# Routing weights spread over the rows by a DMA from DRAM instead of by TensorE passes, with the activation in place in five PSUM banks

### Which function is being tuned?

```python
def _L0_ffn_ref(x, router_w, router_b, w1, b1, w2, b2, sw1, sb1, sw2, sb2):
    E, K, H = (64, 8, 32)
    ES, HS = (2, 256)
    probs = softmax(xf @ router_w + router_b, axis=-1)
    tw, ti = top_k(probs, K)
    tw = tw / sum(tw)
    # each of the 64 experts, on every token, weighted by cw (0 if not chosen)
    h = silu(xf @ W1 + B1) @ W2 + B2
    routed += cw[:, None] * h
    shared = sum over the 2 shared experts of silu(xf @ W1 + B1) @ W2 + B2
    return routed + shared

x = x + layernorm(attention(layernorm(x)))
x = x + layernorm(ffn(layernorm(x)))
```

### What was edited?

Each batch's 64 x 512 routing weights are copied from PSUM to SBUF (`weight_rows`), stored to DRAM, and loaded back sixteen times, once per routed chunk, as 4 rows each repeated over 32 partitions (`wide`, 256 KB per load). VectorE multiplies by `wide` instead of by a PSUM bank. The spreading pass, its constant matrix, and the load and copy of that matrix go. The five PSUM banks all become `ps_hidden`; for routed chunks ScalarE's Silu writes back into its own bank, and an up projection waits for the multiplication five chunks earlier. The store and the loads of all batches but the first are issued from ScalarE's queue, a load nine slots into the batch before; those of the first batch are issued by SyncE. The router's steps move one to three slots earlier.

```diff
@@ buffers
-    w1_hi, w1_lo, w2_hi, w2_lo, spread = over(
+    WIDE_EARLY = 4
+    w1_hi, w1_lo, w2_hi, w2_lo, wide_first = over(
...
-        ("spread", [P, EC * P], F32R))
+        ("wide_first", [P, WIDE_EARLY, S], F32))
+    wide_rest, = over(at_sum, ("wide_rest", [P, EC - WIDE_EARLY, S], F32))
...
-    ps_hidden = half_bank[0:2]
-    ps_weight = half_bank[2:4] + [ps_sum[:]]
+    ps_hidden = half_bank + [ps_sum[:]]
+    HIDDEN = len(ps_hidden)
@@ tables of the router's slots
-                 "logits": -2, "shift": -1, "exp": 0, "top": 2, "match": 3, "pick": 4, "weigh": 5,
-                 "turn_weights": 8, "copy": 9}
+                 "logits": -3, "shift": -2, "exp": -1, "top": 1, "match": 2, "pick": 2, "weigh": 3,
+                 "turn_weights": 5, "copy": 5, "store": 7}
...
+    WIDE_AT, WIDE_FIRST = 9, 12
...
+    def wide_source(b, k):
+
+        return weight_dram[b.const, EPC * k:EPC * k + EPC, :].unsqueeze(1).to_broadcast([EPC, EH, S])
@@ SyncE
+        def store_first_rows():
+            sp.wait_ge(rows_copied, 1)
+            sp.dma_start(weight_dram[0, :, :], weight_rows[0:NE, :]).then_inc(rows_stored, 16)
+            sp.wait_ge(rows_stored, 16)
+            for k in range(EC):
+                if k == WIDE_EARLY:
+                    sp.wait_ge(sums_done, ALL // 2)
+                if k == 2 * WIDE_EARLY:
+                    sp.wait_ge(o_low, NB * PAIRS)
+                sp.dma_start(wide(k), wide_source(Batch(0), k)).then_inc(wide_loaded[k], 16)
@@ ScalarE
         def activate(b, c):
             g = chunk(b, c)
             act.wait_ge(up_done, g + 1)
-            if c < EC:
-                if g >= HIDDEN:
-                    act.wait_ge(weighted, routed_until(g - HIDDEN))
-                dst = hidden[:, g % HIDDEN, :]
-            else:
+            bank = ps_hidden[g % HIDDEN]
+            dst = bank
+            if c >= EC:
                 act.wait_ge(gated_lo_done, g - GATED + 1)
                 dst = gated[:, g % GATED, :]
-            nc.scalar.activation(dst, ps_hidden[c % 2], ACT.Silu, bias=bias_cols[:, c:c + 1]).then_inc(activated, 1)
+            nc.scalar.activation(dst, bank, ACT.Silu, bias=bias_cols[:, c:c + 1]).then_inc(activated, 1)
+
+        def store_rows(c):
+            act.wait_ge(rows_copied, c.const + 1)
+            act.dma_start(weight_dram[c.const, :, :], weight_rows[0:NE, :]).then_inc(rows_stored, 16)
+
+        def load_wide(c, k):
+
+            act.wait_ge(rows_stored, 16 * (c.const + 1))
+            act.wait_ge(weighted, EC * (c.const - 1) + k + 1)
+            act.dma_start(wide(k), wide_source(c, k)).then_inc(wide_loaded[k], 16)
@@ VectorE
+            nc.vector.tensor_copy(weight_rows[0:NE, :], ps_prep[0:NE, :]).then_inc(rows_copied, 1)
...
-            nc.vector.tensor_tensor(gated[:, g % GATED, :], hidden[:, g % HIDDEN, :], ps_weight[c % 3], ALU.mult).then_inc(weighted, 1)
+            dve.wait_ge(wide_loaded[c], 16 * (b.const + 1))
+            nc.vector.tensor_tensor(gated[:, g % GATED, :], ps_hidden[g % HIDDEN], wide(c), ALU.mult).then_inc(weighted, 1)
@@ TensorE
         def up(b, c):
-
+            g = chunk(b, c)
             if c == 0:
                 pe.wait_ge(split_dve, b.nth(1, 1))
-                pe.wait_ge(route_dve, b.nth(ROUTE, ROUTE))
-            if c < EC:
-                if b.has(EC, max(c - 2, 0)):
-                    pe.wait_ge(weighted, b.nth(EC, max(c - 2, 0)))
-                mm(ps_weight[c % 3], spread[:, c * P:(c + 1) * P], weight_t[b.parity][:], start=True, stop=True)
-            if b.has(CHUNKS, c - 1):
-                pe.wait_ge(activated, b.nth(CHUNKS, c - 1))
+            if g >= HIDDEN and (g - HIDDEN) % CHUNKS < EC:
+                pe.wait_ge(weighted, routed_until(g - HIDDEN))
+            elif g >= HIDDEN:
+                pe.wait_ge(activated, g - HIDDEN + 1)
             cols = slice(c * P, (c + 1) * P)
-            out = ps_hidden[c % 2]
+            out = ps_hidden[g % HIDDEN]
```

More of the change, by code:

```diff
@@ L42, in has, with layer_program @@
         return self.const * per_batch + k > 0
-def layer_program(nc, ctx, args, x1_dram, out):
+def layer_program(nc, ctx, args, x1_dram, weight_dram, out):
     (x, Wq, Wk, Wv, Wo, qA, qB, kA, kB, vA, vB, oA, oB, router_w, router_b,
-     w1, b1, w2, b2, sw1, sb1, sw2, sb2, cos_t, sin_t, ident_d, sel_d, sel_m_d, one_hot_d, low_rows_d, spread_d) = args
+     w1, b1, w2, b2, sw1, sb1, sw2, sb2, cos_t, sin_t, ident_d, sel_d, sel_m_d, one_hot_d, low_rows_d) = args
     NB, S, D = x.shape
@@ L63, in layer_program @@
     ROUND_LAG = 2
-    HIDDEN, GATED, SPLITS = 3, 5, 8
+    GATED, SPLITS = 5, 8
     assert D == P and S == 512 and NB % 2 == 0 and NB >= 4
@@ L104, in layer_program @@
     v_sb.append(sb("v_sb1", [P, TT, NKV * HD]))
+    at_sum = next_tensor()
     probs_sum = sb("probs_sum", [P, 2, 2, S])
@@ L153, in layer_program @@
         ("w2_lo", [P, CHUNKS * D], F32R),
-        ("spread", [P, EC * P], F32R))
-    hidden, gated, gated_hi, gated_lo = over(
+        ("wide_first", [P, WIDE_EARLY, S], F32))
+    wide_rest, = over(at_sum, ("wide_rest", [P, EC - WIDE_EARLY, S], F32))
+    gated, gated_hi, gated_lo = over(
         at_block1,
-        ("hidden", [P, HIDDEN, S], F32),
         ("gated", [P, GATED, S], F32),
@@ L160, in layer_program @@
         ("gated_lo", [P, SPLITS, S], F32R))
-    assert (HIDDEN + GATED + 2 * SPLITS) * S * 4 <= at_wqkv - at_block1
+    assert (GATED + 2 * SPLITS) * S * 4 <= at_wqkv - at_block1
     w1_sb, = over(at_wqkv, ("w1_sb", [P, CHUNKS * P], F32))
     w2_sb, = over(at_work, ("w2_sb", [P, CHUNKS * D], F32))
-    spread_raw, = over(at_v0, ("spread_raw", [P, EC * P], F32))
     xe_t, xe_hi0, xe_hi1, xe_lo0, xe_lo1, weight_t0 = over(
@@ L183, in layer_program @@
         ("xe_again", [P, TT, D], F32))
-    out_sb, = over(at_v0, ("out_sb", [P, TT, D], F32))
+    out_sb, weight_rows = over(
+        at_v0,
+        ("out_sb", [P, TT, D], F32),
+        ("weight_rows", [P, S], F32))
     xe_hi, xe_lo, weight_t = [xe_hi0, xe_hi1], [xe_lo0, xe_lo1], [weight_t0, weight_t1]
@@ L281, in layer_program @@
     loaded_w2 = sem("loaded_w2")
-    loaded_spread = sem("loaded_spread")
     set_pe2 = sem("set_pe2")
@@ L298, in layer_program @@
     weight_ready = sem("weight_ready")
+    rows_copied = sem("rows_copied")
+    rows_stored = sem("rows_stored")
+    wide_loaded = [sem(f"wide_loaded{k}") for k in range(EC)]
     up_done = sem("up_done")
@@ L383, in lora_of @@
         return 0 if o < 8 else 1 if o < 10 else 2
-    ROUTER_AT = {"rstd": -15, "stats": -14, "norm0": -11, "norm1": -10, "norm2": -9, "norm3": -8, "turn": -5, "split": -4,
-                 "logits": -2, "shift": -1, "exp": 0, "top": 2, "match": 3, "pick": 4, "weigh": 5,
-                 "turn_weights": 8, "copy": 9}
-    ROUTER_FIRST = {"rstd": 0, "stats": 0, "norm0": 1, "norm1": 1, "norm2": 1, "norm3": 2, "turn": 3, "split": 4,
-                    "logits": 5, "shift": 6, "exp": 7, "top": 8, "match": 8, "pick": 9, "weigh": 9,
-                    "turn_weights": 11, "copy": 12}
+    ROUTER_AT = {"rstd": -15, "stats": -14, "norm0": -11, "norm1": -10, "norm2": -9, "norm3": -8, "turn": -6, "split": -5,
+                 "logits": -3, "shift": -2, "exp": -1, "top": 1, "match": 2, "pick": 2, "weigh": 3,
+                 "turn_weights": 5, "copy": 5, "store": 7}
+    ROUTER_FIRST = {"rstd": 0, "stats": 0, "norm0": 0, "norm1": 0, "norm2": 1, "norm3": 1, "turn": 2, "split": 3,
+                    "logits": 4, "shift": 4, "exp": 5, "top": 6, "match": 6, "pick": 7, "weigh": 7,
+                    "turn_weights": 8, "copy": 9, "store": 10}
+    WIDE_AT, WIDE_FIRST = 9, 12
     Y_COPIED, Y_TURN, Y_STATS, Y_NORM, Y_SUM = 0, 3, 5, 8, 13
@@ L394, in layer_program @@
     ROUTE = 8
-    A_BIAS, A_BIAS_SPLIT, A_W1_SPLIT, A_SPREAD_COPY, A_W2_SPLIT = 1, 2, 3, 8, 9
+    A_BIAS, A_BIAS_SPLIT, A_W1_SPLIT, A_W2_SPLIT = 1, 2, 3, 9
     A_STATS, A_NORM, A_TURN, A_LOGITS, A_SHIFT, A_PICK, A_TURN_W = 10, 11, 12, 12, 13, 14, 15
     PIECES = CHUNKS * P // 512
-    SET_DVE = 4 + 4 * PIECES
+    SET_DVE = 3 + 4 * PIECES
     x_tiles = x.rearrange("b (t p) d -> p (b t) d", p=P)
@@ L426, in chunk, with wide @@
         return b.const * CHUNKS + c
+    def wide(k):
+        return wide_first[:, k, :] if k < WIDE_EARLY else wide_rest[:, k - WIDE_EARLY, :]
+    def wide_source(b, k):
+        return weight_dram[b.const, EPC * k:EPC * k + EPC, :].unsqueeze(1).to_broadcast([EPC, EH, S])
     def routed_until(g):
@@ L488, in load_experts @@
             sp.dma_start(w2_sb[:, EC * D:CHUNKS * D].rearrange("p (c d) -> p c d", d=D), sw2.rearrange("e (c h) d -> h (e c) d", h=P)).then_inc(loaded_w2, 16)
-        def load_spread():
-            sp.wait_ge(pv_done, ALL - PERIODS)
-            sp.dma_start(spread_raw[:], spread_d).then_inc(loaded_spread, 16)
+        def store_first_rows():
[8 more added lines that the diff above has]
+                sp.dma_start(wide(k), wide_source(Batch(0), k)).then_inc(wide_loaded[k], 16)
```

(45 more changed lines are left out.)

### What did one profiled run look like?

The page is one execution under the profiler, slowest core; times in us unless marked ns, Lnnn a source line. Parts: engine busy times, 40 slices in busy tenths (PEclk is TensorE's granted clock), DMA queues, the critical chain, the costliest instruction groups (busy, mean ns, idle before and its releaser), DMA issues.

```text
span 2507.1 us, 35794 instructions
## 1 busy us (share of the span) xinstructions
PE 2349.9 (94%) x13182; PEld 1389.6 (55%) x13182; DVE 1650.0 (66%) x2803; ACT 1265.3 (50%) x1787; POOL 1832.5 (73%) x1350
## 2 busy tenths in 40 slices
PE   7799999999999999999999999999987899999998
PEld 5444544545454544545454545445444777877776
DVE  3666666665757566666657575666685677887775
ACT  1344444444444444444444444444444677777776
POOL 2476777777787777777776877677676577887887
PEclk7899999999999999999999999999999899999999
DMA  1000000000000000000000000000100000000000
GB/s 58 5 1 9 7 8 13 1 13 1 13 1 14 1 14 13 1 13 1 13 1 13 1 13 1 14 9 1 46 27 17 13 26 26 26 13 26 26 22 22
DMA packets 59417, 34.18 MB, mean 14 GB/s; under 512 B 4022, under 2 KB 58340, under 8 KB 58988
## 3 DMA queue, kind: packets, MB, share of 16 engines
q1 hardware_dynamic: 57452, 30.55, 4.3%
q10 hardware_dynamic: 1792, 1.36, 0.2%
HBM read 23.51 MB, written 8.39 MB: 13 GB/s over the span
## 4 chain that ended last, share of the span: by engine, by line
PE 65%; DVE 15%; POOL 7%; issue 7%; ACT 5%; DMA 0%; DVEq 0%; POOLq 0%; SPq 0%; ACTq 0%
PE ps_out L1287 11%; DVE neg_max L892 8%; PE ps_pair L1269 5%; PE ps_pair L1246 4%; ACT probs L665 4%; PE ps_pair L1275 3%; PE ps_pair L1271 3%; PE ps_pair L1273 3%; POOL probs_sum L572 3%; PE ps_pair L1368 3%; PE ps_pair L1370 3%; PE ps_pair L1369 3%; PE ps_prep L1230 2%; PE ps_prep L1223 2%; PE ps_sum L1299 2%
## 5 line engine op out<-in xcount | busy, mean ns | idle before, releaser
L892 DVE TENSOR_REDUCE neg_max<-ps_pair 128x2 f32<-128x1024 f32 x512 | 601.7, 1219 | 174.8 <-PE ps_pair L1246 174.8
L665 ACT ACTIVATE probs<-ps_pair 128x1024 f32<-128x1024 f32 x512 | 502.3, 1028 | 215.4 <-PE ps_pair L1275 213.3
L590 POOL TENSOR_TENSOR gated_lo<-gated,gated_hi 128x512 fp32r<-128x512 f32 x320 | 417.0, 1323 | 113.3 <-ACT gated_hi L720 106.7
L1287 PE MATMUL ps_out<-probs,v_sb 128*64 128x512 f32 x2048 | 497.3, 606 | 0.0
L572 POOL TENSOR_TENSOR probs_sum<-probs_sum,probs 128x1024 f32<-128x1024 f32 x128 | 304.5, 2379 | 214.3 <-ACT probs L665 214.3
L568 POOL TENSOR_TENSOR probs_sum<-probs 128x1024 f32<-128x1024 f32 x128 | 304.3, 2377 | 199.9 <-ACT probs L665 197.8
L575 POOL TENSOR_TENSOR probs_sum<-probs_sum,probs 128x1024 f32<-128x1024 f32 x128 | 302.9, 2367 | 18.9 <-POOL probs_sum L572 0.9
L862 DVE TENSOR_TENSOR rope_c<-ps_prep,cos_sb 128x256 f32<-128x256 f32 (+1 forms) x180 | 108.5, 603 | 255.5 <-PE ps_prep L1225 255.2
L675 ACT ACTIVATE o_t<-ps_out 128x512 f32<-128x512 f32 x128 | 76.5, 598 | 343.4 <-PE ps_out L1287 343.4
L1287 PEld LDWEIGHTS ps_out<-probs,v_sb 128*64 128x64 f32 x2048 | 124.5, 136 | 223.9 <-issue 223.9
L1269 PE MATMUL ps_pair<-q_block,k_pair 64*128 64x512 f32 x1024 | 231.3, 447 | 8.3 <-DVE neg_max L892 8.3
(11 more groups left out here) (197 smaller groups left out, 4414.5 us busy)
## 6 DMA issues: line engine op xcount, KB each, us to landing
x_in<-in_L_attn_x_dram SPq DMA_DIRECT2D x16, 256.0 KB, 3.2
x_again<-in_L_attn_x_dram SPq DMA_DIRECT2D x16, 256.0 KB, 3.5
x_after_attention<-y_t SPq DMA_DIRECT2D x16, 256.0 KB, 2.4
x_in<-x_after_attention SPq DMA_DIRECT2D x16, 256.0 KB, 3.1
xe_again<-x_after_attention SPq DMA_DIRECT2D x16, 256.0 KB, 3.4
out_dram<-out_sb SPq DMA_DIRECT2D x16, 256.0 KB, 2.4
sel_raw<-const_sel_dram SPq DMA_DIRECT2D x1, 1024.0 KB, 7.5
spread_raw<-const_spread_dram SPq DMA_DIRECT2D x1, 1024.0 KB, 7.5
```

Of the source, the lines that this page charges most:

```text
L590: nc.gpsimd.tensor_tensor(gated_lo[:, g % SPLITS, :], gated[:, g % GATED, :], gated_hi[:, g % SPLITS, :].bitcast(F32), ALU.subtract).then_ ...
L665: nc.scalar.activation(probs[:, s % 4, :, :], ps_pair[s % 2][:], ACT.Exp).then_inc(exp_done, 1)
L892: nc.vector.reduce_max(neg_max[:, group % 2, qt, pair % GP:P:HD], ps_pair[i][:], AX_X, negate=True).then_inc(max_done, 1)
L1287: last = mm(ps_out[HD * j:HD * j + HD, :], v_sb[b % 2][:, kt, kv * HD:(kv + 1) * HD], probs[:, s % 4, j, :], start=(kt == 0), stop=(kt == ...
```

### How fast was the old version?

| | |
|---|---|
| time, three runs | 2511.21 us median (2509.0 to 2512.02) |
| the profiled execution | 2509.17 us, span 2507.1 us, mean granted clock 0.982 |
| PE busy over the span | 2349.9 us (94%) |
| PEld | 1389.6 us (55%) |
| DVE | 1650.0 us (66%) |
| ACT | 1265.3 us (50%) |
| POOL | 1832.5 us (73%) |
| DMA | 34.18 MB, mean 14 GB/s |

### What happened to the run time?

The kernel now needs 7.3% more time.

The changed kernel takes 2693.64 us (median of four runs, 2691.67 to 2694.86), against 2510.17 us before: a ratio of 1.0729, 95% interval 1.0711 to 1.0748. It is 183 us slower, where 43 us faster was forecast.

A forecast was written before the change was run, and what follows sets the result against it. TensorE was taken to bound the expert stage; removed passes leave it about 31 us, with engine waits a batch of 31.9 us. Saving 45 us less about 2 us gives 2511 - 43 = 2468 us, range 2438 to 2535 us.

The forecast's parts named there:

- TensorE bounds the stage: Expert stage: TensorE busy 33.75 to 34.0 us of a 34.7 us batch, the other compute engines 27.2 to 28.4 us.
- sixteen removed passes leave it about 31 us of work: Expert stage: sixteen spreading passes of 0.23 us per batch go, 3.7 us of TensorE time, leaving TensorE about 31 us.
- five banks hide its wait for ScalarE: Start of a batch: five banks instead of two should hide TensorE's short wait for ScalarE, whose Silu has 0.70 us on the chain.
- the loads have room: DMAs: 4 MB per batch, about 130 GB/s; one 256 KB load landed in 3.2 us, each has four to six 1.6 us slots.
- Loads with a row repeated 32 times that land late: Rival: such loads land far more slowly than 3.2 us and VectorE waits; no own size or chance, slower overall 0.21.
- the rival that ScalarE's DMA issues don't overlap with its work: Issues at 612 ns each add 10.4 to 27.2 us: batch 37.6 us, kernel 2557 us; no own chance, slower overall 0.21.
- the 17 issues on ScalarE's queue mostly overlap its work: ScalarE's queue: 17 issues take 7 to 10 us per batch beside 27.2 us of work, most running during the instruction before.
- a batch would still save 2.8 us: Expert stage: engines at 28 to 31 us wait now and then, batch 31.9 us; 2.8 us saved sixteen times, 45 us.
- the first batch costs about 2 us: First batch: weights go through DRAM without a lead, taking about 2 us off the 45 us saved.

### Why was the prediction wrong?

**The main cause.** Each load names 4 rows outermost, each repeated 32 times, and ran on 4 of the 16 DMA engines. Its 128 packets of 2 KB, 84 ns each, take 2.7 us there, sixteen loads per batch 43 to 44.5 us, beside some 3 us of other traffic on the same engines; a batch went from 34.8 to 46.9 us, and the kernel from 2510.2 to 2693.6 us. With each row stored four times in DRAM, so that a load names 16 rows, each repeated 8 times, and with the same bytes, packets, issues and issuing queue for the loads (only the store grew, from 128 to 512 KB), the kernel took 2491.9 us instead of 2693.6 and a batch 33.3 us. The profile points at it without an experiment: the loads' queue is busy for 24.6% of sixteen engines, the rate lies flat at 98 to 104 GB/s, four times 24.4, and three to five of the queue's 2 KB packets are under way at once for 89% of the expert stage. With the rows stored four times it is twelve or more for 38% of it, at the same median of 84 ns a packet.

The page "DMA: Bandwidth & Descriptors" of the Trainium skill states this in its section "Why a DMA increments its semaphore by 16 and not by 1": the number of engines is the largest k up to 16 that divides the sizes of the slowest dimensions of both access patterns. By that rule 4 rows against 128 partitions give 4 engines, and 16 against 128 give 16; both traces agree.

**That TensorE bounds the stage, that sixteen removed passes leave it about 31 us of work, and that five banks hide its wait for ScalarE: right for TensorE's own work.** With the rows stored four times it is busy for 30.6 to 30.9 us of a batch, against the 31 us forecast, and its waits for ScalarE's Silu (7.6 us from 2100 to 2400 us in the kernel before) are gone. But it no longer bounds the stage alone, as a batch takes 33.3 us.

**That the loads have room: wrong, and this turned the sign.** The prediction set 4 MB per batch, 130 GB/s, against one 256 KB load that landed in 3.2 us, and gave the loads no term in its sum; they set the batch at 46.9 us. That load has 128 partitions outermost and 512-byte packets, and a median landing of one transfer on idle engines says how late the first one is, not how many fit in a batch. The step to make was the count of packets per engine: 16 x 128 packets over 16 engines at 84 ns are 11 us per batch and fit, over 4 engines they are 43 us and don't. Loads with a row repeated 32 times that land late were named as a rival, but without a price, and their cause is the four engines and not the repeating; the price given, 2557 us, belonged to the rival that ScalarE's DMA issues don't overlap with its work.

**That the 17 issues on ScalarE's queue mostly overlap its work: right, with the DMA engines in step.** With 16 rows per load, an issue took 0.53 us, seventeen of them 9 us of a batch as forecast (7 to 10 us), and moving all the loads to SyncE's queue changed the time from 2491.9 to 2491.5 us. When the four engines were behind, one issue took up to 5.2 us, and the same move of the loads of 4 rows, which also lets them be issued earlier, gave back 28 of the 183 us (2665.9 us, one run). What ScalarE's queue lost was a second cost of the same cause, not the cause.

**That a batch would still save 2.8 us: too much by nearly half, even without loads.** The sum was TensorE's 31 us and 0.9 us for engines that wait for each other, 31.9 us. With no loads after the first batch, so that every batch was weighted with the first one's weights, the kernel took 2486.5 us, 24 us less than before, and a batch 33.3 instead of 31.9 us. Of the 3.7 us forecast to come free on TensorE, most turned into waits of 2.7 us per batch, since its program also holds, between the chunks, the turning of the router's weights, of the normed rows and of the last batch's sum, for all of which it waits on VectorE. Putting the router's steps back into their old slots as well gave only 8 us more (2478.3 us, a batch of 33.0 us); with real loads that would put the store in slot 10, behind slot 9 in which the first load of the next batch is issued. Then GpSimd's `gated_lo` was the largest entry of the chain, 29.9% of a stretch of 40 us. The other three engines had 27 to 28 us of work in a batch. So the waiting for each other that the sum put at 0.9 us measured 2 to 2.5 us; that a chain through all the engines at each change of batch makes up the part which the slots don't explain is read from the profile and wasn't tested.

**That the first batch costs about 2 us: too little, and the missing part is the second batch's.** The result of the first batch is copied out of PSUM at 1986.7 us in the kernel before and at 1986.0 us with the later loads left out, which is about what the sum had (1986.7 - 2.8 + 2 = 1985.9). With the later loads in place and the rows stored four times it is 1993.5 us. The second batch's weights have no lead either: their store stands on the chain for 4.55 us from 1968.4 us on, with seven issues of the loads behind it, and TensorE's passes after it take 0.43 instead of 0.23 us for a while. That is 7.5 us of start, and it accounts for the difference between these two profiled executions (2492.9 and 2485.4 us; 5.4 us between the medians), as their later batches are equally long.

**The clock.** In the changed kernel TensorE had 0.83 to 0.93 of its full clock in the expert stage, where from 1940 to 2690 us it stood waiting for VectorE's tiles `weight_split`, `x_norm` and `ye_t` for 157 us while VectorE waited 245 us for the loads; with the rows stored four times, the windows from 2000 to 2400 us show 1.00. The Trainium skill, page "TensorE: Matmul & The Clock Gate", section "HAM oscillation — how this bites in real kernels", tells of such drops in kernels whose TensorE keeps waiting; the two traces agree. Here the lower clock goes away together with the waits. What it added to the 183 us wasn't measured apart: in the changed kernel passes of 0.43 us, where 0.23 us is usual, stand on the chain after the waits at 2304 and 2324 us.

### What carries over to other kernels?

Before a DMA is put on the path of every tile, count its packets per engine: read the outermost dimension of both sides, divide the packets by the engines that it allows, and multiply by the time of one packet and by the number of loads in a period. In the profile, a queue whose share sits at a round fraction (24.6%, 4 of 16) with a flat rate can be a full set of too few engines, as here, and not an idle one. And where work is taken off the busiest engine while three others stand at 80% of it, the saving need not be the work: here 24 us came of 60, and 18 us with the loads in place.

### What did the runs show of the hardware?

A DMA issue of 0.51 us on an instruction queue becomes 2.0 us in the median and up to 5.2 us when the DMA engines are behind with that queue's earlier transfers, and it blocks what stands behind it on that engine. The bystanders suffered as well. SyncE's 256 KB load of `x_in` from DRAM landed in 10.8 us in the changed kernel (first line) instead of 3.1 us before (second line):

```profile
x_in<-x_after_attention SPq DMA_DIRECT2D x16, 256.0 KB, 10.8
x_in<-x_after_attention SPq DMA_DIRECT2D x16, 256.0 KB, 3.1
```

That it is held up by its share on the four full engines fits the packets: between 2160 and 2260 us SyncE's traffic ran at up to 127 GB/s in a slice of 2.5 us and then for three slices at only 18 to 20 GB/s. It wasn't tried apart; with the loads on all engines `x_in` landed in 6.1 us.
